# GpSimd makes the high-code products of the first block of a graph kernel's edge sort

### What does this kernel compute?

```python
def _L0_gnn_ref(input, heads, tails, rel, W_self, b_self, W_rel, b_rel):
    h_self = input @ W_self.T + b_self
    H_all = jnp.einsum('rod,nd->rno', W_rel, input) + b_rel[:, None, :]
    msg_to_heads = H_all[rel, tails]
    msg_to_tails = H_all[rel + R, heads]
    agg = segment_sum(msg_to_heads, heads, N) + segment_sum(msg_to_tails, tails, N)
    return relu(h_self + agg)

x = x + _L0_gnn_ref(layernorm(x), src, dst, edge_type_8, ...)
x = x + _L0_ffn_ref(layernorm(x)[None], L0_ffn_W)[0]    # one of 8 weight matrices per row
```

### What does the change do?

GpSimd makes the product of column one-hots and high codes for all groups of the first direction's first block, in a loop ahead of its gathers. VectorE leaves out that product and the wait in front of it in this block, and makes it as before in the other seven. The data, the buffers and the semaphores are the same.

```diff
@@ gpsimd, after the memset of acc and before the wait on gath_free
+            for i in range(GROUPS[0]):
+                (f, n), wide = group_columns(0, i), COLS[0][1]
+                pool.wait_ge(hot_ready, i + 1)
+                nc.gpsimd.tensor_tensor(mov[:, i % 2, 0:n, 0:wide].rearrange("p n (a s) -> p n a s", s=2),
+                                        ohc[:, i % 2, 0:n, 0:wide].rearrange("p n (a s) -> p n a s", s=2),
+                                        paired(e_hi[0][:, 2 * f:2 * (f + n)], n, wide), ALU.mult).then_inc(high_ready, 1)
@@ vector, hot_codes(blk, i)
-                dve.wait_ge(hot_ready, g + 1)
-                V.tensor_tensor(mov[:, g % 2, 0:n, 0:wide].rearrange("p n (a s) -> p n a s", s=2),
-                                ohc[:, g % 2, 0:n, 0:wide].rearrange("p n (a s) -> p n a s", s=2),
-                                paired(e_hi[d][:, 2 * f:2 * (f + n)], n, wide), ALU.mult).then_inc(high_ready, 1)
+                if blk:
+                    dve.wait_ge(hot_ready, g + 1)
+                    V.tensor_tensor(mov[:, g % 2, 0:n, 0:wide].rearrange("p n (a s) -> p n a s", s=2),
+                                    ohc[:, g % 2, 0:n, 0:wide].rearrange("p n (a s) -> p n a s", s=2),
+                                    paired(e_hi[d][:, 2 * f:2 * (f + n)], n, wide), ALU.mult).then_inc(high_ready, 1)
```

### What did one profiled run look like?

How to read it: one execution, slowest core, us unless ns; L and a number is a source line. 1 busy time by engine, 2 the same in 40 slices (tenths; PEclk the granted TensorE clock), 3 DMA queues, 4 the chain that set the end, 5 groups by cost and what they waited for, 6 DMA issues and landing times.

```text
span 2511.4 us, 43912 instructions
## 1 busy us (share of the span) xinstructions
PE 2044.7 (81%) x9498; PEld 942.3 (38%) x9499; DVE 1804.2 (72%) x4148; ACT 1008.5 (40%) x2131; POOL 1316.7 (52%) x1336
## 2 busy tenths in 40 slices
PE   3699989999999999989999987888776666665277
PEld 2344444444444444444444433333232222221143
DVE  6567887986777777777788867879798555455911
ACT  5545656545444544444344424424244100000422
POOL 1000000005666666666777657777777777776344
PEclk9999999999999999999999999999999788788589
DMA  9333222336877777777888867776777777776654
GB/s 338 117 114 116 101 93 105 109 116 218 243 229 243 232 227 233 230 223 215 272 259 258 251 196 203 202 206 189 207 202 200 238 234 222 232 221 196 220 180 136
DMA packets 213801, 503.87 MB, mean 201 GB/s; under 512 B 29381, under 2 KB 62149, under 8 KB 213570
## 3 DMA queue, kind: packets, MB, share of 16 engines
q0 software_dynamic: 106432, 348.09, 47.6%
q10 hardware_dynamic: 86256, 113.01, 12.8%
q1 hardware_dynamic: 20882, 40.08, 4.5%
HBM read 401.57 MB, written 101.71 MB: 200 GB/s over the span
## 4 chain that ended last, share of the span: by engine, by line
PE 49%; POOL 20%; DVE 12%; issue 10%; DMA 4%; ACT 3%; DVEq 1%; ACTq 1%; SPq 0%; POOLq 0%
POOL gath L406 19%; PE bank L685 15%; PE bank L652 9%; PE bank L654 9%; PE bank L653 9%; PE bank L666 4%; DVE trow L1081 2%; DMA gath<-ffn_rows,wstage 2%; DVE acc L1075 1%; PE bank L635 1%; DVE ohc L1042 1%; DVE gath L911 1%; DVE ohr L1039 1%; DVE mov L1047 1%; DMA gath<-table,gidx 1%
## 5 line engine op out<-in xcount | busy, mean ns | idle before, releaser
L406 POOL DMA_INDIRECT gath<-table,gidx x1252 | 1228.2, 981 | 1016.1 <-DMA table<-trow 534.0
L685 PE MATMUL bank<-gath,oh 128*128 x3112 | 825.9, 403 | 262.8 <-SPq L344 155.2
L1075 DVE SCALAR_TENSOR_TENSOR acc<-bank,ex,acc 128x512 f32 x778 | 583.8, 750 | 252.7 <-PE bank L685 197.7
L685 PEld LDWEIGHTS bank<-gath,oh 128*128 128x128 f16 x3112 | 313.4, 101 | 712.8 <-issue 504.8
L652 PE MATMUL bank<-big 128*128 128x512 f16 x1360 | 518.5, 381 | 24.8 <-ACT bank L508 22.8
L653 PE MATMUL bank<-big 128*128 128x512 f16 x1360 | 517.5, 381 | 0.0
L654 PE MATMUL bank<-big 128*128 128x512 f16 x1360 | 517.5, 380 | 0.0
L508 ACT ACTIVATE bank<-bias,ex 128x512 f32<-128x512 f32 x340 | 234.6, 690 | 319.5 <-DVE trow L1081 215.4
L515 ACT ACTIVATE trow<-bank 128x512 f16<-128x512 f32 x320 | 189.9, 593 | 301.4 <-PE bank L654 298.0
L1081 DVE SCALAR_TENSOR_TENSOR trow<-bank,trow 128x512 f16<-128x512 f32 x320 | 220.1, 688 | 114.9 <-ACT trow L515 111.4
L529 ACT ACTIVATE mov<-ohc,big 128x156 f16<-128x156 f16 (+1 forms) x626 | 213.9, 413 | 197.3 <-DVE ohc L1042 197.3
(11 more groups left out here) (207 smaller groups left out, 1253.6 us busy)
## 6 DMA issues: line engine op xcount, KB each, us to landing
table<-trow ACTq DMA_DIRECT2D x320, 256.0 KB, 2.6
gath<-table,gidx POOLq DMA_INDIRECT x1252, 3.9
big<-in_L_gnn_W_rel SPq DMA_DIRECT2D x16, 1024.0 KB, 6.8
wstage<-in_L_gnn_W_rel ACTq DMA_DIRECT2D x60, 256.0 KB, 3.0
big<-in_L_ffn_W ACTq DMA_DIRECT2D x8, 1024.0 KB, 5.7
ffn_rows<-acc SPq DMA_DIRECT2D x20, 256.0 KB, 2.0
ffn_rows<-trow SPq DMA_DIRECT2D x20, 256.0 KB, 2.0
gath<-in_x SPq DMA_DIRECT2D x19, 256.0 KB, 2.9
```

Of the source, the lines that this page charges most:

```text
L406: pool.indirect_dma_start(out=gath[:, v * 2 * D:(v + 1) * 2 * D], out_offset=None, in_=table[d].ap(), in_offset=bass.IndirectOffsetOnAxis( ...
L685: mm = nc.tensor.matmul(ps, oh[:, e % HOTS, v * P:(v + 1) * P], gath[:, bass.ds(rows_at + (2 * v + h) * D, D)], start=(v == 0 and h == 0), ...
L1075: V.scalar_tensor_tensor(out=tile, in0=ag[e % 3][:, :], scalar=agg_scale, in1=tile, op0=ALU.mult, op1=ALU.add).then_inc(agg_read, 1)
```

### What were the times without the change?

| | before |
|---|---|
| median of 3 runs | 2514.36 us (2507.0 to 2516.58) |
| the profiled execution, its own time | 2513.19 us |
| its span in the profile | 2511.4 us |
| PE busy | 2044.7 us (81%) |
| DVE busy | 1804.2 us (72%) |
| POOL busy | 1316.7 us (52%) |
| ACT busy | 1008.5 us (40%) |

### What did the forecast say?

VectorE was taken to set the pace while ranking edges. A loss of 0.6 us a group over 28 groups, 17 us, plus 2 us for the other groups, on 2514 us, gave 2533 us, range 2508 to 2552.

### What happened to the run time?

The edit hardly moved the run time (+0.21%).

| | before | after |
|---|---|---|
| median of 20 runs each | 2511.78 us | 2518.11 us |
| ratio to before, 95% interval | | 1.0021 [1.0013, 1.0029] |
| the profiled execution's span | 2511.4 us | 2516.2 us |
| DVE busy | 1804.2 us | 1805.5 us |
| POOL busy | 1316.7 us | 1370.0 us |

The change costs 0.21%, by the ratio 5.3 us (3.3 to 7.3). VectorE is busy for 1.3 us more than before, although 39 products of 0.48 us (0.51 us each from start to start) left it. That is the first thing to look at.

What follows compares the result with a forecast made beforehand.

Steps and rivals of the forecast that it cites:

- What sets the pace: While VectorE ranks the edges it sets the pace; removing its product saves 0.51 us a group, some 12 us at best.
- What the change adds: GpSimd's product, estimated at 1.4 us for 624 elements, does not run side by side with VectorE's operations that read SBUF.
- the loss a group: In the ranking stretches, a net loss of 0.6 us for each of 28 groups, 17 us.
- The place it called the bad one: GpSimd between two of the scans and predicated copy behind the one-hots: VectorE stands up to 1.4 us, 0.9 us lost a group.
- The other groups: The first block's groups outside the 28 in ranking stretches, where VectorE has slack: 2 us lost in all.
- All later stages shift by as much: Stages after the first block start later by the same delay, as nothing there waits for slack of its own.
- The strongest way to the other side: Scans do not collide with GpSimd, its product hides, and the time falls by 10 us to 2504 us.

### Why was the prediction wrong?

It forecast 2533 us, 19 us more than the 2514 us of the three runs it started from, and thought a loss of over 0.5% the likeliest. The kernel took 2518.1 us against 2511.8 us, a loss of 0.21%: the right way and by the right mechanism, with the cost about three times too large.

**What sets the pace: right.** The prediction said that VectorE's product lies on the path while VectorE ranks the edges, and put the saving at 12 us at best. With the product left out on both engines the block's last group started 12.1 us earlier, and the kernel took 2501.0 us against 2513.7 us.

**What the change adds: the right mechanism.** The prediction said that GpSimd and VectorE do not work side by side, from one VectorE operation late in the kernel that had stretched to the end of GpSimd's. The same happens here. GpSimd gets in between the two scans that follow the one-hots, and the second takes 1327 ns instead of 547 ns. **This is the main cause of the measured outcome: 0.78 us held against 0.51 us saved, a net loss of 0.24 us a group over 25 groups, 6.05 us.** Moving the scan's zeros to PSUM, so that it reads one tensor from SBUF, turned the loss of 5 us into a gain of 8 us (2503.5 us against 2511.6 us with the same edit and the product left on VectorE). The Trainium skill, in "SBUF — State Buffer", "SBUF: two separate sides", lists which operations contend, among them one with two SBUF inputs against a GpSimd operation that reads SBUF; the PSUM run agrees. A single tensor in SBUF is not always enough to stay clear: the operations that count the edges, with one tensor, never took more than 316 ns beside GpSimd's product, but a cast with one tensor was held (1.39 us instead of 0.49 us).

**The step that failed: the loss a group.** The prediction took 0.6 us, a middle between 0.9 us (VectorE stands for GpSimd's whole 1.4 us, less 0.51 us) and 0.2 us (GpSimd gets in beside an operation on PSUM). The place it called the bad one was the one that came, but the hold there was 0.78 us and not 1.4 us. By its record, in which GpSimd's times are rough, the 1.39 us fall into three parts. The first 0.4 us run beside the first scan (304.19 to about 304.6 us), 0.16 us of it spent waiting, as the instruction takes 1.23 us where nothing stands against it. The last 0.2 us run beside the second scan, which must have started by 305.39 us to end at 305.93 us, while GpSimd's record ends at 305.58 us. What is left in the middle is the hold. The prediction had rested the whole 1.4 us on the lock that the Trainium skill, in "SBUF — State Buffer", "SBUF: two separate sides", says is held for the whole instruction; against a record of 1.39 us the hold was 0.78 us, and the measurement decides. With half the elements it was 0.26 us. So the loss was 0.24 us a group. Of the 28 groups that the prediction counted beside ranking, one lies beside the unpacking of the second direction's edges and one beside counting; of the other 26 the last comes behind the last point that was compared. Over 25 groups the 17 us became 6 us. The lower of its two values, 0.2 us, came out near the measured one by chance: it was meant for another place.

**The other groups.** The prediction gave them 2 us in all. Those beside counting lost nothing, and with GpSimd's product only there the kernel stood at 0.9995 of before. The one beside the unpacking of the second direction's edges lost 0.38 us, where the cast was held for 0.90 us and the product was saved. Behind a wait of 4.7 us for that unpacking, another 1.30 us went to TensorE's lower clock, which it kept for longer than before; with no product on either engine the same place lost 1.48 us, so it is not the work of GpSimd's product. Whether it comes with any change of the schedule or by chance stays open.

**All later stages shift by as much: nearly.** At the block's last group the trace is 7.7 us behind, at the last gather of table rows 5.5 us, and the runs say 5.3 us (3.3 to 7.3). That the delay shrinks on the way is seen in one pair of traces and is not shown to be more than spread.

**The strongest way to the other side** was named as "scans do not collide", with 2504 us. They did collide. When the collision was taken away, the kernel took 2503.5 us.

### What carries over to other kernels?

Before an idle GpSimd gets elementwise work, look at what the VectorE stream does in the instructions right behind the hand-over: if they read two tensors from SBUF, count GpSimd's streaming time as VectorE's time. Here that was 0.78 us paid for 0.51 us saved. Operations with one tensor have to be looked at one by one: a cast was held, a counting operation was not. It can be a matter of one operand: a constant moved to PSUM made the same hand-over pay. And where one engine's stretched record shows a collision, measure the stretch, not the other engine's duration: here 0.6 of GpSimd's 1.39 us held nobody.

### What did the runs show of the hardware?

- A VectorE scan of 158 elements a partition with both tensors in SBUF waited 0.78 us for a GpSimd product of 624 elements, and 0.26 us for one of 312; with one of its tensors in PSUM it waited not at all (543 ns).
- The hold goes both ways: GpSimd's product took 1.23 us when nothing stood against it, 1.39 us behind a scan and 1.52 us behind a VectorE product.
- A cast of 626 elements from int32 to f32, with a single tensor in SBUF, was held too (1.39 us instead of 0.49 us), and a counting operation that sums up its output (309 ns) was not.
- After 4.7 us without work TensorE was granted 0.51 of its clock over 5.6 us of dense matmuls; before the change, after 4.3 us, 0.67 over 4.4 us.
